# Layer 0's tail in a four-layer graph kernel: GpSimd finishes two chunks, ScalarE takes squares, the order around chunk 3 is changed

**Profiler page.** The page is one execution under the profiler, slowest core; times in us unless marked ns, Lnnn a source line. Parts: engine busy times, 40 slices in busy tenths (PEclk is TensorE's granted clock), DMA queues, the critical chain, the costliest instruction groups (busy, mean ns, idle before and its releaser), DMA issues.

```text
span 164.6 us, 3247 instructions
## 1 busy us (share of the span) xinstructions
PE 113.5 (69%) x1312; PEld 67.7 (41%) x1312; DVE 101.4 (62%) x230; ACT 69.7 (42%) x115; POOL 57.5 (35%) x72
## 2 busy tenths in 40 slices
PE   0000279979793497896669699999989989994000
PEld 0000157947452163354222265776446734464000
DVE  0053988899899939984972003445402698847881
ACT  0011214775786188819526951214033321239440
POOL 0000054062829709223523002234400554641391
PEclk9999999999999789999955879999999999999755
DMA  4999999999999910000000000000000000000006
GB/s 83 263 281 286 302 292 358 360 351 361 355 356 351 343 50 0 4 0 4 0 0 6 0 4 0 0 0 4 0 0 0 0 4 0 2 0 0 0 6 121
DMA packets 13950, 18.73 MB, mean 114 GB/s; under 512 B 5360, under 2 KB 5488, under 8 KB 13936
## 3 DMA queue, kind: packets, MB, share of 16 engines
q1 hardware_dynamic: 7584, 9.47, 19.7%
q10 hardware_dynamic: 6352, 9.05, 18.1%
HBM read 18.00 MB, written 0.52 MB: 113 GB/s over the span
## 4 chain that ended last, share of the span: by engine, by line
PE 44%; DVE 27%; DMA 7%; ACT 7%; POOL 4%; issue 4%; ACTq 3%; POOLq 1%; DVEq 0%
PE psN L918 8%; PE psS L978 8%; DMA stage<-adj 7%; PE psS L918 6%; PE psC L918 5%; DVE AT L630 4%; ACT WT L461 4%; DVE AT L631 4%; POOL root L333 3%; ACTq L415 3%; PE psN L956 2%; DVE XP L636 2%; PE psC L1017 2%; PE psH L970 2%; PE psH L1077 2%
## 5 line engine op out<-in xcount | busy, mean ns | idle before, releaser
L461 ACT ACTIVATE WT<-psC 128x1024 int16<-128x1024 f32 x32 | 30.7, 1023 | 14.4 <-PE psC L1022 14.4
L333 POOL TENSOR_TENSOR root<-var,power 128x4 f32<-128x4 f32 (+1 forms) x16 | 18.9, 1184 | 42.7 <-DVE var L709 22.4
L970 PE MATMUL psH<-AT,cb 128*32 128x256 bf16 (+2 forms) x128 | 5.8, 310 | 22.2 <-DVE AT L631 22.2
L630 DVE STREAM_TRANSPOSE AT<-stage 128x1024 bf16<-128x1024 bf16 x10 | 13.1, 1312 | 10.9 <-DMA stage<-adj 10.9
L978 PE MATMUL psS<-AT,XP 128*128 128x256 bf16 (+2 forms) x128 | 17.8, 292 | 0.0
L725 DVE TENSOR_TENSOR t<-psH,XB 128x256 f32<-128x256 f32 x4 | 1.7, 424 | 21.7 <-PE psH L1078 14.3
L978 PEld LDWEIGHTS psS<-AT,XP 128*128 128x128 f16 x128 | 12.3, 106 | 4.8 <-issue 1.8
L918 PE MATMUL psN<-AT,XP 128*128 128x512 bf16 x48 | 13.6, 422 | 0.6 <-DVE XP L636 0.4
L970 PEld LDWEIGHTS psH<-AT,cb 128*32 128x32 bf16 x128 | 2.9, 104 | 24.9 <-issue 19.1
L918 PE MATMUL psS<-AT,XP 128*128 128x512 bf16 x48 | 12.7, 409 | 0.0
L631 DVE STREAM_TRANSPOSE AT<-stage 128x1024 bf16<-128x1024 bf16 x10 | 12.7, 1268 | 0.0
(11 more groups left out here) (169 smaller groups left out, 229.1 us busy)
## 6 DMA issues: line engine op xcount, KB each, us to landing
stage<-adj SPq DMA_DIRECT2D x20, 256.0 KB, 13.0
stage<-adj ACTq DMA_DIRECT2D x20, 256.0 KB, 12.3
WT<-adj ACTq DMA_DIRECT2D x12, 256.0 KB, 12.0
WT<-adj SPq DMA_DIRECT2D x12, 256.0 KB, 17.8
out<-X SPq DMA_DIRECT2D x6, 64.0 KB, 1.8
weights<-weights_packed SPq DMA_DIRECT2D x1, 353.5 KB, 17.0
cb<-constants_packed ACTq DMA_DIRECT2D x1, 264.2 KB, 13.3
X<-x SPq DMA_DIRECT2D x2, 128.0 KB, 7.2
```

The lines of the kernel that those rows point to most:

```text
L333: nc.gpsimd.tensor_tensor(root[:, e, 0:n], var[:, e, 0:n], power[:, 0:n, 0:NR], ALU.pow).then_inc(root_ready, 1)
L461: nc.scalar.activation(WT[:, e, tiles], psC[:, PAIRS * h:PAIRS * (h + 1)], ACT.Relu).then_inc(chain_taken, 1)
L630: nc.vector.transpose(to[:, :, :, :, 0], halves[:, :, 0, :, :, 1])
L970: ins = nc.tensor.matmul(psH[QD * g:QD * (g + 1), cols], one, AT[:, NQ * g + k, e, cols], start=(k == 0), stop=(k == NR - 1))
```

**Starting point.**

| | before |
|---|---|
| time, median of 3 runs | 166.46 us (166.46 to 169.85) |
| profiled execution, its time and span | 166.43 us, 164.6 us |
| mean granted TensorE clock | 0.928 |
| TensorE busy | 113.5 us (69%) |
| VectorE busy | 101.4 us (62%) |
| ScalarE busy | 69.7 us (42%) |
| GpSimd busy | 57.5 us (35%) |

**Computes.**

```python
# layer 0
deg = clip(sum(adj, axis=1) + 1, 1)
out = relu(concat([X, (adj @ X + X) / deg]) @ W + b)
out = out / max(norm(out, axis=1), 1e-12)
# layer 1
u = tanh(concat([X, t]) @ W1 + b1) @ W2 + b2
XB = X @ B.T
out = u + adj @ XB - sum(adj, axis=1) * XB
# layer 2: each row weighs its last 100 neighbours by powers of 1/2
support = X @ weight
out = w @ support + bias        # w from cumsum(adj != 0, axis=1)
# layer 3
out = logmap(adj @ expmap(X)) @ kernel + bias
# after each layer
x = layernorm(x + out)
```

**Change tried.** For chunks 0 and 1, GpSimd now does everything after the relu except the row sums, which stay on VectorE: squares, centring, both roots, the residual and the split into parts that VectorE did. Their layer-1 diagonals and residuals come after both chunks. For chunks 2 and 3, ScalarE does the squares and VectorE the rest, with relu and the combination pulled ahead in its order. The seven blocks of weight columns are centred in one step while the tiles load, instead of one early and six after the last tile. On TensorE the sums and degrees of chunk 2 come before chain step 6, and chunk 1's transpose, first sums and hidden product move from before chunk 3's counts to behind its dense product. The diff, shortened to the changed lines and their neighbours:

```diff
...
@@ -196,6 +197,9 @@
+        def rooted(l, e):
+            return finished(l, e) - 2
+
         def parts_count(l, e):
@@ -289,27 +293,28 @@
-            def square_relu(e):
+            def finish0(e):
+                cs = chunk(e)
+                ye, te, xe = v[:, cs, 0:D], t[:, cs], X[:, cs]
                 pool.wait_ge(y_ready, e + 1)
-                ye = v[:, chunk(e), 0:D]
-                nc.gpsimd.tensor_tensor(X[:, chunk(e)], ye, ye, ALU.mult).then_inc(ysq_ready, 1)
-
-            def centre_relu(e):
+                nc.gpsimd.tensor_tensor(xe, ye, ye, ALU.mult).then_inc(ysq_ready, 1)
                 pool.wait_ge(ymean_ready, e + 1)
-                ye = v[:, chunk(e), 0:D]
-                step(nc.gpsimd.tensor_tensor(ye, ye, per_node(ymean[:, chunk(e)]), ALU.add))
-
-            def combine(e):
-                te = t[:, chunk(e)]
-                pool.wait_ge(ssroot_ready, e + 1)
-                step(nc.gpsimd.tensor_tensor(te, v[:, chunk(e), 0:D], per_node(ssroot[:, chunk(e)]), ALU.mult))
-                step(nc.gpsimd.tensor_tensor(te, te, XB[:, chunk(e)], ALU.add))
-                nc.gpsimd.tensor_tensor(X[:, chunk(e)], te, te, ALU.mult).then_inc(tsq_ready, 1)
-
-            def scale_rows(e):
-                pool.wait_ge(root_ready, e + 1)
-                nc.gpsimd.tensor_tensor(X[:, chunk(e)], t[:, chunk(e)], per_node(root[:, e, 0]), ALU.mult
-                                        ).then_inc(x_ready, 1)
+                step(nc.gpsimd.tensor_tensor(ye, ye, per_node(ymean[:, cs]), ALU.add))
+                pool.wait_ge(ss_ready, e + 1)
+                step(nc.gpsimd.tensor_tensor(ssroot[:, cs], ss[:, cs], power[:, 0, 0:NR], ALU.pow))
+                step(nc.gpsimd.tensor_tensor(te, ye, per_node(ssroot[:, cs]), ALU.mult))
+                step(nc.gpsimd.tensor_tensor(te, te, XB[:, cs], ALU.add))
+                nc.gpsimd.tensor_tensor(xe, te, te, ALU.mult).then_inc(tsq_ready, 1)
+                weigh(e + 1)
+                pool.wait_ge(var_ready, e + 1)
+                step(nc.gpsimd.tensor_scalar(var[:, e, 0], var[:, e, 1], 1.0 / D, LN_EPS, ALU.mult, ALU.add))
+                step(nc.gpsimd.tensor_tensor(root[:, e, 0], var[:, e, 0], power[:, 0, 0:NR], ALU.pow))
+                nc.gpsimd.tensor_tensor(xe, te, per_node(root[:, e, 0]), ALU.mult).then_inc(x_ready, 1)
+                pool.wait_ge(x_ready, e + 1)
+                to = XP[:, 1, cs]
+                step(nc.gpsimd.tensor_scalar(ye, xe, PART_SCALE[1], None, ALU.mult))
+                step(nc.gpsimd.tensor_copy(to[:, :, 0:D], ye))
+                nc.gpsimd.tensor_tensor(to[:, :, D:2 * D], ye, to[:, :, 0:D], ALU.subtract).then_inc(parts_ready, 1)
@@ -374,24 +379,18 @@
             pool.wait_ge(consts_loaded, 16)
-            for e in range(NE - 2):
-                square_relu(e)
-                centre_relu(e)
-                l2_root(e)
-                combine(e)
-                weigh(e + 1)
-                var_root(0, e)
-                scale_rows(e)
+            finish0(0)
+            finish0(1)
+            for e in range(2):
                 diagonals(e)
                 residual(1, e)
-            diagonals(2)
             l2_root(2)
             weigh(3)
-            diagonals(3)
             var_root(0, 2)
...
             var_root(0, 3)
-            pool.wait_ge(parts_ready, parts_count(1, 3))
+            diagonals(2)
+            diagonals(3)
             residual(1, 2)
@@ -430,6 +429,8 @@
                     act.wait_ge(z_ready, e - 1)
+                if l == 1 and e == 0:
+                    act.wait_ge(transposed, 11)
                 to = xt0[:, e % 2] if l == 0 else xtL[:, e]
@@ -481,6 +482,16 @@
                                      ).then_inc(square_ready, 1)
+
+            def square_relu(e):
+                act.wait_ge(y_ready, e + 1)
+                act.wait_ge(xc_ready, 1)
+                nc.scalar.activation(X[:, chunk(e)], v[:, chunk(e), 0:D], ACT.Square).then_inc(ysq_ready, 1)
+
+            def squares0(e):
+                act.wait_ge(combined, e - 1)
+                nc.scalar.activation(v[:, chunk(e), 0:D], t[:, chunk(e)], ACT.Square, scale=0.125
+                                     ).then_inc(tsq_ready, 1)
@@ -545,21 +556,25 @@
             take_counts(2)
-            take_step(6)
             take_spread(2)
             take_sum(0, 2)
+            take_step(6)
             take_step(7)
...
             take_step(8)
-            take_xt(1, 1)
             take_step(9)
-            take_hidden(1)
+            square_relu(2)
             take_step(10)
...
             take_spread(3)
+            squares0(2)
             take_step(11)
+            take_xt(1, 1)
+            square_relu(3)
+            take_hidden(1)
             take_step(12)
+            squares0(3)
             take_xt(1, 2)
@@ -653,52 +668,49 @@
-            def sums0(e):
+            def row_mean(e):
                 cs = chunk(e)
...
                 nc.vector.tensor_scalar(ymean[:, cs], ymean[:, cs], -1.0 / D, None, ALU.mult).then_inc(ymean_ready, 1)
+
+            def row_squares(e):
+                cs = chunk(e)
                 dve.wait_ge(ysq_ready, e + 1)
...
+            def row_variance(e):
+                dve.wait_ge(tsq_ready, e + 1)
+                nc.vector.tensor_reduce(var[:, e, 1], X[:, chunk(e)], AX_X, ALU.add).then_inc(var_ready, 1)
+
+            def mean0(e):
+                cs = chunk(e)
+                ye = v[:, cs, 0:D]
+                dve.wait_ge(y_ready, e + 1)
+                step(nc.vector.tensor_reduce(ymean[:, cs], ye, AX_X, ALU.add))
+                dve.wait_ge(ysq_ready, e + 1)
+                step(nc.vector.scalar_tensor_tensor(ye, per_node(ymean[:, cs]), -1.0 / D, ye, ALU.mult, ALU.add))
+                step(nc.vector.tensor_reduce(ss[:, cs], X[:, cs], AX_X, ALU.add))
+                nc.vector.tensor_tensor(ss[:, cs], ss[:, cs], floor[:, cs], ALU.max).then_inc(ss_ready, 1)
+
+            def centre():
+                k = len(CENTRED)
+                rows = W(CENTRED[0], CENTRED[-1]).rearrange("p (k f) -> p k f", f=D)
+                dve.wait_ge(weights_loaded, 16)
+                step(nc.vector.tensor_reduce(wmean[:], rows, AX_X, ALU.add))
+                nc.vector.scalar_tensor_tensor(rows, wmean[:].unsqueeze(2).to_broadcast([P, k, D]), -1.0 / D,
+                                               rows, ALU.mult, ALU.add).then_inc(centred, 1)
+
+            def combine0(e):
+                te = t[:, chunk(e)]
+                dve.wait_ge(ssroot_ready, e - 1)
+                step(nc.vector.tensor_tensor(te, v[:, chunk(e), 0:D], per_node(ssroot[:, chunk(e)]), ALU.mult))
+                nc.vector.tensor_tensor(te, te, XB[:, chunk(e)], ALU.add).then_inc(combined, 1)
+
             def variance0(e):
                 dve.wait_ge(tsq_ready, e + 1)
-                step(nc.vector.tensor_reduce(var[:, e, 1], X[:, chunk(e)], AX_X, ALU.add))
-                nc.vector.tensor_scalar(var[:, e, 0], var[:, e, 1], 1.0 / D, LN_EPS, ALU.mult, ALU.add
-                                        ).then_inc(var_ready, 1)
-
-            def split1(e):
-                dve.wait_ge(x_ready, e + 1)
-                split(1, e, X[:, chunk(e)], PART_SCALE[1])
-
-            def centre(first, last):
-                k = CENTRED.index(last) - CENTRED.index(first) + 1
-                rows = W(first, last).rearrange("p (k f) -> p k f", f=D)
-                step(nc.vector.tensor_reduce(wmean[:, 0:k], rows, AX_X, ALU.add))
-                nc.vector.scalar_tensor_tensor(rows, wmean[:, 0:k].unsqueeze(2).to_broadcast([P, k, D]), -1.0 / D,
-                                               rows, ALU.mult, ALU.add).then_inc(centred, 1)
-
-            def activate0(e):
-                ye = v[:, chunk(e), 0:D]
-                dve.wait_ge(dense_taken, e + 1)
-                step(nc.vector.tensor_scalar(ye, t[:, chunk(e)], 0.0, None, ALU.max))
-                step(nc.vector.tensor_tensor(u[:], ye, ye, ALU.mult))
-                step(nc.vector.tensor_reduce(ss[:, chunk(e)], u[:], AX_X, ALU.add))
-                nc.vector.tensor_tensor(ss[:, chunk(e)], ss[:, chunk(e)], floor[:, chunk(e)], ALU.max
-                                        ).then_inc(ss_ready, 1)
-                step(nc.vector.tensor_reduce(ymean[:, chunk(e)], ye, AX_X, ALU.add))
-                step(nc.vector.scalar_tensor_tensor(ye, per_node(ymean[:, chunk(e)]), -1.0 / D, ye, ALU.mult, ALU.add))
-
-            def combine0(e):
-                te = t[:, chunk(e)]
-                dve.wait_ge(ssroot_ready, e + 1)
-                step(nc.vector.tensor_tensor(te, v[:, chunk(e), 0:D], per_node(ssroot[:, chunk(e)]), ALU.mult))
-                step(nc.vector.tensor_tensor(te, te, XB[:, chunk(e)], ALU.add))
-                step(nc.vector.tensor_tensor(u[:], te, te, ALU.mult))
-                step(nc.vector.tensor_reduce(var[:, e, 1], u[:], AX_X, ALU.add))
```

(64 more changed lines are left out.)

**Estimate beforehand.** No engine was taken as full from about 50 to 97 us; TensorE's 2.89 us wait for chunk 2's parts from VectorE counted most. Sum: 166.46 - 4.0 - 1.3 + 1.2 = 162.4 us, range 160.4 to 165.0.

**After the run.** The edit saved 3.8% of the run time.

| | before | after |
|---|---|---|
| time, median of 4 executions each | 166.73 us | 161.62 us (160.03 to 164.77) |
| ratio of after to before, 95% interval | | 0.962 [0.956, 0.968] |
| the same with 10 executions against 19 in a later batch | | 0.975 [0.966, 0.985] |
| profiled execution, its time and span | 166.43, 164.6 us | 162.69, 160.9 us |
| second profile of the changed kernel, time and span | | 160.52, 158.7 us |

The change made the kernel faster, by 4 us to 6 us. Part of it arises early: chunk 1's degrees start between 43.05 and 48.35 us in the 16 profiles, and where they start at 47 us or later the granted clock was 0.50 to 0.86 from 36 to 44 us.

The account below looks back on a forecast made before the run.

Parts of the forecast that it names:

- the earlier parts: VectorE's path to chunk 2's parts: combining before the wait for chunk 3's counts brings them to about 79.6 us, 4 us earlier.
- the moved matmuls as a guest in the gap: TensorE ahead of chunk 2's transpose: about 2.4 us of postponed work fills its gap.
- TensorE's last layer-1 blocks: Last four blocks of the first layer-1 sum: start near 89.2 us instead of 93.22, 4 us earlier.
- 1.3 us for matmuls back at the full clock: The last blocks' four matmuls and those after them: about 1.3 us more gained if TensorE's clock stays up.
- 1.2 us taken off for ScalarE's squares queuing behind its chain passes: ScalarE: squares queue behind its 1.9 us chain steps, taking about 1.2 us off the gain.
- The 166.46 us that the sum started from: Starting time of the kernel before, from which the forecast took 4.0 and 1.3 us and added 1.2.
- The other side that was named: Chunk 1's squares on GpSimd at double cost delay VectorE's transposes some 4 us: 170 us; slower by over 2% given 0.06.

**Why the time fell by more than was forecast.**

**The main cause.** Before, TensorE stood idle 2.89 us ahead of chunk 2's transpose, waiting for parts that ended at 83.59 us, and in that profile it ran behind the wait at 0.52 of its clock from 85 to 90 us and 0.82 from 90 to 95. After, that wait is gone: the transpose starts with the parts 2.9 us old, and the clock is 1.0 from 80 us on. From chunk 3's degrees to layer 1's dense product it took 21.61 us before and 16.5 to 17.3 us in the two profiles after, and from there to the end 66.4 to 66.7 us in all. In these profiles the clock alone is worth most of that difference: with idle matmuls put into the wait of the kernel before, and its parts no earlier, the same stretch took 17.34 us at the full clock. From chunk 1's degrees to that product it is 53.80 us before, 49.63 with the wait filled, and 47.37 and 48.20 after.

**Two changes remove that wait, and either one does.** VectorE's order alone, put into the kernel before with chunk 2's root ahead of chunk 3's weighing, gave 159.65 us at the lowest and 47.04 us from chunk 1's degrees to layer 1's dense product. The changed kernel with that order taken back gave 159.63 and 47.72 us: there chunk 1's matmuls, 2.2 us that now stand behind chunk 3's degrees, fill the time until the parts come. The changed kernel itself reached 158.77 us. The prediction treated the earlier parts as the cause and the moved matmuls as a guest in the gap; for the wait they are substitutes, so their gains do not add. That either one brings the whole gain in every execution is not shown: the changed kernel with chunk 1's matmuls put back had no wait ahead of that transpose either, but ran at half clock from about 80 to 87 us and took 161.73 us at the lowest of four executions.

**Right for chunk 2's parts, and partly by luck for what follows.** The forecast had the parts near 79.6 us, 4 us earlier, and TensorE's last layer-1 blocks therefore near 89.2 us, 4 us earlier. In a second profile of the changed kernel, an execution of 160.52 us that reaches chunk 1's degrees together with the profile of before (44.09 and 44.12 us), the parts ended at 79.98 us and the blocks started at 89.19 us, 4.03 us earlier. But the transpose that reads the parts started only 0.83 us earlier, behind chunk 1's matmuls. From it to the blocks it took 6.28 us instead of 9.48; in the kernel before with the wait filled it took 7.05 us, with the parts no earlier (one record is missing there, so up to 0.2 us less). So about 2.4 of the 4.0 us came by the clock alone, without earlier parts.

**Mis-sized: the clock.** The forecast gave 1.3 us for matmuls back at the full clock behind those blocks. From the blocks' start to layer 1's dense product it took 4.70 us before (93.22 to 97.92) and 3.10 us after (89.19 to 92.29): 1.6 us. With the 2.4 us ahead of the blocks, which the forecast had put down to the earlier parts, the clock was worth about 4 us in this profile of before.

**The step that failed: 1.2 us taken off for ScalarE's squares queuing behind its chain passes.** The squares did queue, but it cost chunk 2's parts nothing. Timeline of the first profile of after (an execution of 162.69 us), VectorE and ScalarE, around chunk 2's second square:

```profile
75.11 0.42 DVE L709 TENSOR_TENSOR t<-t,XB 128x256 f32<-128x256 f32 x1
...
78.74 0.40 ACT L493 ACTIVATE v<-t 128x256 f32<-128x256 f32 x1
...
79.17 0.42 DVE L713 TENSOR_REDUCE var<-v 128x4 f32<-128x260 f32 x1 [0.71 <-ACT v L493]
80.22 0.42 DVE L665 TENSOR_TENSOR t<-psH,Z 128x256 f32<-128x256 f32 x1 [0.62 <-PE psH L1091]
```

The square starts 3.2 us behind the end of its input (75.53 us), since two chain passes and three others stand ahead of it in ScalarE's list, and VectorE waits 0.71 us for it. But next in VectorE's order stands the taking of chunk 3's dense product from TensorE, for which it waits another 0.62 us; chunk 2 is normalised behind that. With the squares back on VectorE the kernel took 159.47 us at the lowest and 162.27 us in the middle, as the changed kernel does within the spread (158.77 and 162.78 us). Without that term the sum is 166.46 - 4.0 - 1.6 = 160.9 us, and 0.3 us more came behind. The two least disturbed of the first four executions took 160.03 and 160.55 us, 160.3 in the mean, where the forecast's range began at 160.4.

**Not seen: chain step 6.** Putting chunk 2's sums and degrees ahead of it brought those degrees 0.6 to 0.9 us earlier (16.66 us behind chunk 1's before, 15.76 and 15.85 after; 17.11 with the step put back, 16.48 beside it at the same clock). The forecast's earlier blocks held that by luck: 0.8 of the 4.0 us.

**The baseline.** The 166.46 us that the sum started from go with a profile that has a half-clock stretch behind the wait. Of 19 later executions of the kernel before the lowest is 162.85 us, of 10 of the changed kernel 158.77 us: 4.1 us, the size that was forecast, from a start 3.6 us lower and to an end 3.6 us lower than the forecast's. As these executions lack some of the lost clock that the sum counted as gain, this does not confirm its terms. Filling the gap with idle matmuls in the kernel before kept the clock at 1.0 behind it and took 4.3 us out of that stretch of the profile, yet the ratio of the times was 0.998 [0.986, 1.010], and the lowest time 161.82 us. So the price of the gap differs from execution to execution; how often it falls due was not measured.

The Trainium skill, "TensorE: Matmul & The Clock Gate", section "HAM oscillation — how this bites in real kernels", says that a wait of TensorE that is long enough puts it back to the half clock. The two profiles of before fit that: behind the same 2.9 us of idle time the clock was 0.50 from 84 to 88 us in one and 0.72 from 86 to 90 us in the other. But in the changed kernel with chunk 1's matmuls put back it fell to half at about 80 us, where TensorE's longest wait in the 10 us before was 1.11 us. So the long wait is not the only thing that can bring the half clock here.

**The other side that was named,** GpSimd's passes at double cost, did not come: 0.88, 0.40 and 0.65 us, and chunk 1 is taken up 7.60 us behind its degrees, 7.69 before. Splitting on VectorE instead cost 0.86 us later on, between chunk 2's and chunk 3's degrees (one profile each).

**What holds the stretch now** is ScalarE's list. The chain of waits of the second profile of after runs from chunk 3's row mean and sum of squares on VectorE through GpSimd's root and VectorE's combination to chunk 3's square on ScalarE, and from there through ScalarE's passes:

```profile
81.49 1.02 POOL ssroot L332
...
82.53 0.44 DVE t L708
...
82.99 0.43 DVE t L709
...
83.45 0.42 ACT v L493
83.87 0.48 ACT stage L436
84.35 1.83 ACT WT L462 x2
86.18 0.58 ACT stage L478
86.76 1.83 ACT WT L462 x2
```

The square (L493) stands in order ahead of the chain passes (L462), so these wait for VectorE. Putting the squares back on VectorE saved nothing: in that kernel's profile TensorE's last blocks wait 1.10 us for chunk 3's parts from VectorE instead. ScalarE's list also counts ahead of chunk 3's degrees: starting chain step 10 inside chunk 3's sums made the way from chunk 2's to chunk 3's degrees 1.2 us shorter (15.09 to 13.92) and gave 157.83 us at the lowest, beside 162.99 us of the kernel before in the same batch.

**What to carry to other kernels.**

When an engine waits for a result, look for both cures, the result sooner and other work in the wait, and expect one gain from the two. When a later mark moves by the amount that was forecast, read the marks on the way to it as well: here the parts came 3.6 and the last blocks 4.0 us earlier, but the transpose between them only 0.8. Work that waits for nothing more belongs ahead of a wait in an engine's list; changing orders alone gave here as much as changing them and moving work between engines. Before a sum starts from a measured time, ask which stretches of its profile at half clock another execution may lack.

**What the hardware did that was not expected.**

GpSimd and VectorE slowed each other where the change put GpSimd's diagonals beside chunk 3's normalisation. Timeline of the second profile of after:

```profile
85.38 2.22 POOL L343 TENSOR_TENSOR diag<-cb,ndeg 128x512 f16<-128x512 bf16 x2
85.44 1.26 DVE L728 TENSOR_TENSOR X<-t,root 128x256 f32<-128x256 f32 x1 [1.12 <-POOL root L338]
86.74 1.01 DVE L650 TENSOR_SCALAR XP<-X 128x256 f16<-128x256 f32 x1
87.56 1.65 POOL L351 TENSOR_TENSOR XB<-X,weights 128x256 f32<-128x256 f32 x2
87.78 0.84 DVE L651 SCALAR_TENSOR_TENSOR XP<-X,XP 128x256 f16<-128x256 f32 x1
```

The same three VectorE passes took 0.43, 0.30 and 0.42 us in the kernel before, where GpSimd was idle meanwhile: 2 us more. GpSimd's two passes behind the diagonals took 1.65 us instead of 1.41. VectorE's passes end at 88.62 us and the blocks that read them start at 89.19 us, so it cost nothing yet; with the squares back on VectorE the same passes ended later, and TensorE waited 1.10 us for them. The Trainium skill, "SBUF — State Buffer", section "SBUF: two separate sides", says that a GpSimd instruction and a VectorE instruction that has two inputs in SBUF, or runs in a 2-port mode, share a pair of ports, which the one that starts first holds to its end while the other waits. The rows fit: two GpSimd passes fill 85.38 to 87.60 us, and the first two VectorE passes, of which the first has two inputs, take 0.83 and 0.71 us longer.

The kernel before had the same thing at a place where it did count: beside chunk 2's combination, on the way to its parts, where GpSimd multiplied with the degrees and made one diagonal. Timeline of the profile of before:

```profile
77.23 0.72 DVE L697 TENSOR_TENSOR t<-t,XB 128x256 f32<-128x256 f32 x1
77.98 1.14 DVE L698 TENSOR_TENSOR u<-t 128x256 f32<-128x256 f32 x1
```

The same two passes took 0.42 us each in the kernel before with the combination pulled ahead, where GpSimd stood idle beside them: 1.0 us.
